# One round of row maxima for a cross block, one context store, and merge transfers on ScalarE's queue

**Profiler page.** How to read it: one execution, slowest core, us unless ns; L and a number is a source line. 1 busy time by engine, 2 the same in 40 slices (tenths; PEclk the granted TensorE clock), 3 DMA queues, 4 the chain that set the end, 5 groups by cost and what they waited for, 6 DMA issues and landing times.

```text
span 2722.9 us, 55574 instructions
## 1 busy us (share of the span) xinstructions
PE 2592.7 (95%) x19774; PEld 1871.0 (69%) x19774; DVE 1772.4 (65%) x4435; ACT 1510.7 (55%) x2471; POOL 658.4 (24%) x650
## 2 busy tenths in 40 slices
PE   7789999999999999989999999999999999999987
PEld 5557777777776766656677777776776777777766
DVE  4467656755765565777675767675776777677741
ACT  1335566566565554445666666655655555655562
POOL 2013212212222222212222222222332232323220
PEclk9889999999999987888999999999999999999988
DMA  6344334334334454545343434343334343434310
GB/s 201 117 132 131 117 103 146 101 103 139 108 102 131 150 183 138 175 159 166 109 153 102 146 114 148 113 142 112 116 118 153 101 144 98 135 108 147 94 62 16
DMA packets 317577, 342.69 MB, mean 126 GB/s; under 512 B 90874, under 2 KB 208474, under 8 KB 316988
## 3 DMA queue, kind: packets, MB, share of 16 engines
q1 hardware_dynamic: 284860, 292.06, 34.5%
q10 hardware_dynamic: 32256, 47.07, 4.8%
q0 software_dynamic: 192, 0.01, 0.0%
HBM read 203.42 MB, written 118.31 MB: 118 GB/s over the span
## 4 chain that ended last, share of the span: by engine, by line
PE 76%; DVE 12%; SPq 3%; issue 3%; DMA 3%; ACT 2%; POOL 0%; ACTq 0%; DVEq 0%; POOLq 0%
PE gen L1342 12%; PE gen L1351 11%; PE gen L1238 11%; PE gen L1204 11%; PE gen L1322 10%; DVE row_max L1671 5%; PE score L1296 4%; PE score L1251 3%; PE score L1280 3%; PE score L1266 3%; PE score L1302 3%; PE gen L1213 3%; DVE xhat L1586 1%; DVE max_tok L1686 1%; DVE stats L1574 1%
## 5 line engine op out<-in xcount | busy, mean ns | idle before, releaser
L1489 ACT ACTIVATE probs<-score 128x1024 f32<-128x1024 f32 (+1 forms) x576 | 572.3, 1027 | 331.0 <-PE score L1296 216.1
L1671 DVE TENSOR_REDUCE row_max<-score 128x4 f32<-128x1024 f32 (+1 forms) x640 | 648.5, 1044 | 139.8 <-PE score L1280 95.6
L1342 PE MATMUL gen<-xnT,w_w1M 128*128 128x256 f32 x1536 | 374.3, 393 | 2.2 <-ACT xnT L1429 2.2
L1351 PE MATMUL gen<-w_w2M,hT 128*128 128x256 f32 x1536 | 354.7, 385 | 3.0 <-ACT hT L1513 3.0
L1342 PEld LDWEIGHTS gen<-xnT,w_w1M 128*128 128x128 f32 x1536 | 284.9, 193 | 65.1 <-issue 18.2
L1351 PEld LDWEIGHTS gen<-w_w2M,hT 128*128 128x128 f32 x1536 | 286.5, 191 | 56.9 <-issue 18.3
L1523 POOL TENSOR_TENSOR rstd<-var_eps,minus_half 128x2 f32<-128x2 f32 x160 | 112.4, 703 | 864.2 <-DVE var_eps L1580 863.9
L1531 POOL TENSOR_TENSOR xnT<-xnT,xhat 128x512 f32<-128x512 f32 x112 | 142.5, 1272 | 597.0 <-DVE xhat L1700 578.3
L1498 ACT COPY oT<-gen 128x512 f32<-128x512 f32 x224 | 132.0, 589 | 218.6 <-PE gen L1322 210.8
L1429 ACT ACTIVATE xnT<-gen,mod_all 128x256 f32<-128x256 f32 x288 | 147.0, 568 | 181.3 <-PE gen L1213 180.0
L1720 DVE TENSOR_TENSOR xhat<-gen,gate 128x256 f32<-128x256 f32 (+1 forms) x112 | 60.1, 537 | 228.0 <-PE gen L1351 154.8
(11 more groups left out here) (160 smaller groups left out, 4131.0 us busy)
## 6 DMA issues: line engine op xcount, KB each, us to landing
q_stack<-parts_scratch SPq DMA_DIRECT2D x336, 256.0 KB
parts_scratch<-parts ACTq DMA_DIRECT2D x160, 256.0 KB, 2.5
parts_scratch<-parts SPq DMA_DIRECT2D x160, 256.0 KB, 2.6
k_self<-parts_scratch SPq DMA_DIRECT2D x144, 256.0 KB, 3.9
k_cross<-parts_scratch SPq DMA_DIRECT2D x192, 78.0 KB, 2.4
xnT<-oT SPq DMA_DIRECT2D x224, 64.0 KB, 1.8
x_scratch<-x SPq DMA_DIRECT2D x48, 256.0 KB, 3.3
x_in<-x_scratch SPq DMA_DIRECT2D x48, 256.0 KB, 2.8
```

What stands on the lines that cost most here:

```text
L1342: mm = pe.matmul(buf[:, i * S:i * S + S], w["M"]["w1"][:, fc, col:col + P], xnT[s][:, fc, :], start=fc == 0, stop=fc == FC - 1)
L1351: mm = pe.matmul(buf[:, 0:D], hT[:, j, c * P:c * P + P], w["M"]["w2"][:, j, :], start=j == 0, stop=j == FFC - 1)
L1489: act.activation(probs[st.probs][0:keys, :, :], score[st.fill.buf][0:keys, :, :].rearrange("p a (r q) -> p (a r) q", r=2), ACT.Exp, bias=k ...
L1671: dve.tensor_reduce(dst, src, AX_X, ALU.max).then_inc(max_done[b], 1)
```

**Old kernel.**

- time, median of 3 runs: 2713.38 us (2712.58 to 2728.46)
- the profiled execution's own time: 2724.64 us, span 2722.9 us
- mean granted clock of TensorE: 0.961 of full
- TensorE (matmul) busy: 2592.7 us, 95%
- VectorE busy: 1772.4 us, 65%
- ScalarE busy: 1510.7 us, 55%
- GpSimd busy: 658.4 us, 24%
- chain that ended last, by engine: PE 76%, DVE 12%, SyncE's queue 3%, issue 3%, DMA 3%, ACT 2%
- DMA packets of SyncE's and ScalarE's queues: 34.5% and 4.8% of 16 engines' span

**Reference program.**

```python
def _L1_xcond_ref(x_q, x_kv, t_vec, Wq, bq, Wkv, bkv, Wp, bp, Wss_q, bss_q, Wss_kv, bss_kv):
    xq = _ada_ln(x_q, t_vec, Wss_q, bss_q)
    xkv = _ada_ln(x_kv, t_vec, Wss_kv, bss_kv)
    q = (xq @ Wq + bq).reshape(B, Lq, nh, dh)
    kv = (xkv @ Wkv + bkv).reshape(B, Lkv, 2, nh, dh)
    k = kv[:, :, 0]
    v = kv[:, :, 1]
    scores = jnp.einsum('bqhd,bkhd->bhqk', q, k) / jnp.sqrt(jnp.float32(dh))
    attn = jax.nn.softmax(scores, axis=-1)
    out = jnp.einsum('bhqk,bkhd->bqhd', attn, v).reshape(B, Lq, H)
    return x_q + (out @ Wp + bp)

x = _L0_xcond_ref(x, cond_1024, ctx_1024, ...)
x = _L1_xcond_ref(x, ctx_1024, cond_1024, ...)
x = _L2_xcond_ref(x, cond_1024, ctx_1024, ...)
x = _L3_xcond_ref(x, cond_1024[:, None, :], ctx_1024, ...)
```

**Change tried.** In the cross blocks (`blk.whole` is false) `mx`, `sm` and `sd` exist once, for all heads, where they were once for each half; self blocks keep two. The order of the columns of the maxima changes with it (`columns_of`, `column`). The context's keys (`way` 2) are stored by one transfer of both parts on SyncE's queue, where the high part went by ScalarE's queue and the low part by SyncE's. The transfer of the odd heads (`sh`) of cross blocks is issued by ScalarE and no longer by SyncE. The planner's priorities `FIRST` and its constants `MARGIN` and `AGE` have other values, so that the order of all steps on all engines is another.

```diff
--- before.py
+++ after.py
@@ -103,8 +103,8 @@
 HOP = {"pe": 0.29, "act": 0.21, "dve": 0.14, "pool": 0.12, "sp": 0.1}
 TABLE = 1.28
 TRANSFERS = ("ldx", "ldc", "ldg", "stx", "zq", "sm", "sd", "sg", "sh", "ldw", "ph", "pw", "lh", "ll", "la", "ms")
-FIRST = {"ce": 15.3, "dv": 0.7, "ex": -9.3, "ge": 5.3, "hi": 11.9, "ldc": 8.9, "ldg": 13.3, "ldx": 13.4, "lh": -6.3, "ln": -5.3, "lo": 0.5, "mr": 2.3, "out": 3.8, "ph": -2.2, "pv": -6.8, "pw": 2.6, "qkv": -6.1, "rp": -8.7, "rt": -6.9, "sd": -0.6, "stx": 4.2, "up": -1.9, "ve": -10.0, "xT": -2.5, "xe": 8.2, "zq": 13.4}
-MARGIN, AGE, STAY = 1.4, 16, 4
+FIRST = {"S": 2.5, "ce": 15.3, "cl": 4.2, "dv": -3.6, "ex": -5.2, "ge": 15.3, "hi": 20.3, "ldc": 19.7, "ldg": 17.0, "ldx": 10.1, "lh": -6.3, "ln": -6.6, "lo": 8.1, "mr": 2.3, "mx": 5.7, "out": 3.8, "ph": -2.2, "pv": -6.6, "pw": 6.0, "qkv": -6.1, "res": -10.1, "rp": -1.8, "rt": -6.9, "sd": 9.4, "sg": -3.1, "sh": 10.2, "sm": 4.1, "stx": 6.3, "up": -0.1, "ve": -10.0, "xT": -2.5, "xb": -13.1, "xe": 8.4, "zq": 6.6}
+MARGIN, AGE, STAY = 1.38, 15.7, 4
 ISSUE = {"ldw": 2.5, "la": 0.5, "ms": 0.4, "zq": 0.55, "lh": 1.27, "ll": 0.63, "sm": 0.56, "sd": 0.53, "sg": 1.08, "sh": 0.53}
 TILES = {"S": "rows", "ST": "rows", "W": "columns"}
 SWITCH = {("whole", "rows"): 0.095, ("rows", "whole"): 0.095, ("rows", "columns"): 0.095, ("columns", "rows"): 0.1,
@@ -177,7 +177,7 @@
     if name == "lo" and blk.rope:
         gives += ("turned",)
     if name in ("ph", "pw"):
-        gives += ("parts",)
+        gives += ("parts",) if blk.whole or j == 0 else ("parts", "parts")
     if name == "qkv" and j == 1:
         takes += ("own",) if blk.whole else ("cross",)
     if name == "zq":
@@ -328,7 +328,9 @@
             low = add("lo", j, "dve", [high], None if blk.rope else fill)
             none = add("zq", j, "sp", [xe]) if j == 0 else None
             before = () if blk.whole or j == 0 else self.ends.get((slot, "context"), ())
-            loads = [add("lh", j, "sp", [add("ph", j, "act", [high, *before]), none]), add("ll", j, "sp", [add("pw", j, "sp", [low, *before]), none])]
+            stored = add("pw", j, "sp", [low, *before])
+            ready = stored if not blk.whole and j else add("ph", j, "act", [high])
+            loads = [add("lh", j, "sp", [ready, none]), add("ll", j, "sp", [stored, none])]
             if not blk.whole and j:
                 self.ends[slot, "context"] = loads
             return loads
@@ -359,8 +361,9 @@
             maxima.append(add("mr", u, "dve", [rows], rows))
         spread = []
         for h in range(HALVES):
-            mx = add("mx", h, "dve", maxima[h * n:h * n + n])
-            spread = [add("sd", h, "sp", [add("sm", h, "sp", [mx])])]
+            if blk.whole or h == 0:
+                mx = add("mx", h, "dve", maxima[h * n:h * n + n] if blk.whole else maxima)
+                spread = [add("sd", h, "sp", [add("sm", h, "sp", [mx])])]
             for u in range(h * n, h * n + n):
                 columns = add("ST", u, "pe", spread)
                 exps.append(add("ex", u, "act", [columns], columns))
@@ -372,7 +375,7 @@
                 sums.append(add("W", g, "pe", own + [value] + sums))
             pv = add("pv", h, "act", sums, sums[0])
             gathered.append(add("sg", h, "sp", [pv]))
-            placed.append(add("sh", h, "sp", [pv]))
+            placed.append(add("sh", h, "sp" if blk.whole else "act", [pv]))
         scaled = add("nm", 0, "pool", [add("dv", 0, "dve", gathered)] + placed)
         out = add("out", 0, "pe", [scaled])
         return add("res", 0, "dve", [out] + ready_x, out)
@@ -461,7 +464,7 @@
                 took, wants = st.cost + switch(st),  {"ex": "exp", "ge": st.blk.gelu}.get(st.name)
                 if wants and wants != table:
                     table, took = wants, took + TABLE
-                busy[eng] = now + (took if eng != "sp" and st.name != "ph" else ISSUE.get(st.name, 0.43))
+                busy[eng] = now + (took if st.name not in TRANSFERS else ISSUE.get(st.name, 0.43))
                 events.append((busy[eng], None))
                 events.append((now + took + HOP[eng], st))
             if started:
@@ -938,6 +941,10 @@
 
             return rows_ready[st.j][st.slot], 16 * (2 * st.nth_part - 1)
 
+        def columns_of(st):
+
+            return slice(st.j, PAIRS, FC) if st.blk.whole else slice(0, PAIRS)
+
         def rows_placed(st):
 
             return rows_ready[st.j][st.slot], 16 * 2 * st.nth_part
@@ -962,7 +969,8 @@
 
         def wait_parts(eng, st):
 
-            eng.wait_ge(*stored_high(of(st, "ph", st.j)))
+            if way(st) != 2:
+                eng.wait_ge(*stored_high(of(st, "ph", st.j)))
             eng.wait_ge(*stored_low(of(st, "pw", st.j)))
 
         def way(st):
@@ -1046,8 +1054,11 @@
                 def store_low(st):
                     n = width(st)
                     sp.wait_ge(*lo_finished(of(st, "lo", st.j)))
-                    if way(st) == 2 and st.nth_way > 1:
-                        sp.wait_ge(*placed_before(st))
+                    if way(st) == 2:
+                        if st.nth_way > 1:
+                            sp.wait_ge(*placed_before(st))
+                        sp.dma_start(parts_dram[st.slot, 2, :, :, 0:n], parts_of(st).bitcast(F32)[:, :, 0:n]).then_inc(low_stored[2][st.slot], 16)
+                        return
                     sp.dma_start(parts_dram[st.slot, way(st), :, 1, 0:n], parts_of(st).bitcast(F32)[:, 1, 0:n]).then_inc(low_stored[way(st)][st.slot], 16)
 
                 def rows_of(st):
@@ -1068,7 +1079,10 @@
                         before = of(st, "qkv", 1).prior["own" if way(st) == 1 else "cross"]
                         if before is not None:
                             sp.wait_ge(weighed, before.nth_all)
-                    sp.wait_ge(*stored_high(of(st, "ph", st.j)))
+                    if way(st) == 2:
+                        sp.wait_ge(*stored_low(of(st, "pw", st.j)))
+                    else:
+                        sp.wait_ge(*stored_high(of(st, "ph", st.j)))
                     src = parts_dram[st.slot, way(st), :, 0, 0:width(st)].rearrange("(i e) k -> e i k", i=PAIRS // FC)
                     for part in ((1, 2), (1, 3), (1, 3))[way(st)]:
                         sp.dma_start(rows_of(st)[part:P:4], src).then_inc(parts_placed[way(st)][st.slot], 16)
@@ -1094,10 +1108,10 @@
 
                 def place_maxima(st):
 
-                    s, h, pairs = st.slot, st.j, PAIRS // HALVES
+                    s, h = st.slot, st.j
                     sp.wait_ge(*maxima_stored(of(st, "sm", h)))
-                    src = max_dram[s, h].rearrange("(g n) k -> g n k", n=PAIRS)[:, h * pairs:(h + 1) * pairs]
-                    sp.dma_start(queries_of(st)[0:P:32, h:PAIRS:FC, :].bitcast(F32), src).then_inc(rows_ready[h][s], 16)
+                    src = max_dram[s, h].rearrange("(g n) k -> g n k", n=PAIRS)[:, columns_of(st)]
+                    sp.dma_start(queries_of(st)[0:P:32, columns_of(st), :].bitcast(F32), src).then_inc(rows_ready[h][s], 16)
 
                 def place_sums(st):
                     s, h, buf = st.slot, st.j, of(st, "pv", st.j).buf
@@ -1283,7 +1297,7 @@
 
                 def score_columns(st):
                     s, blk, u = st.slot, st.blk, st.j
-                    h, queries = u // (blk.uses // HALVES), queries_of(st)
+                    h, queries = u // (blk.uses // HALVES) if blk.whole else 0, queries_of(st)
                     keys = k_self[own(st)] if blk.whole else k_cross[cross_of(st)]
                     pe.wait_ge(*rows_placed(of(st, "sd", h)))
                     buf = fill_scores(st)
@@ -1415,9 +1429,12 @@
 
                     n = width(st)
                     act.wait_ge(hi_done, of(st, "hi", st.j).nth_all)
-                    if way(st) == 2 and st.nth_way > 1:
-                        act.wait_ge(*placed_before(st))
                     act.dma_start(parts_dram[st.slot, way(st), :, 0, 0:n], parts_of(st).bitcast(F32)[:, 0, 0:n]).then_inc(high_stored[way(st)][st.slot], 16)
+
+                def place_heads(st):
+                    s, h, buf = st.slot, st.j, of(st, "pv", st.j).buf
+                    act.wait_ge(*moved(of(st, "pv", h).fill))
+                    act.dma_start(atT[s][1:P:2, h, :], oT[buf][1:P:2, 0, :]).then_inc(heads_placed[buf], 16)
 
                 def modulated(st, out, buf, pair, width, stride):
 
@@ -1461,6 +1478,8 @@
                         ins.then_inc(gen_moved[st.fill.buf], 1)
                     elif st.name == "ph":
                         store_high(st)
+                    elif st.name == "sh":
+                        place_heads(st)
                     elif st.name == "hi":
                         high = by_chunk(st, parts_of(st)[:, 0, :])
                         if blk.rope:
@@ -1664,23 +1683,24 @@
                     dve.wait_ge(*score_filled(st.fill))
                     if st.blk.whole:
                         src = score[b][:, :, :].rearrange("p h (c k) -> p h c k", c=TC)
```

(13 more changed lines are left out.)

**After the run.** Run time went down by 0.77%.

| | before | after |
|---|---|---|
| time, median of 8 runs each | 2714.77 us (2710.86 to 2728.46) | 2697.55 us (2688.98 to 2706.32) |
| ratio | 1 | 0.9923 (95% interval 0.9903 to 0.9942) |
| span of the profiled execution | 2722.9 us | 2700.0 us |
| TensorE busy, idle | 2592.7 us, 130.2 us | 2581.8 us, 118.2 us |
| mean granted clock of TensorE | 0.961 | 0.968 |

The changed kernel is 0.8% faster, about 17 us. The profiled execution of the kernel before took 2724.64 us, 10 us above its median, and that of the kernel after 2701.83 us, 4 us above; so the two spans differ by more than the medians do.

What follows compares the result with a forecast made beforehand. TensorE was taken to bound the kernel, so only idle time and low clock could return: 13 us of idle time and 10 us of clock, 2713 - 23 = 2690 us, range 2640 to 2730.

Steps and rivals of the forecast that it cites:

- only its idle time and a low clock can come back: Whole run: TensorE is busy 2592.7 of 2722.9 us with all matmuls kept, leaving 130.2 us idle and lost clock recoverable.
- 13 us of idle time: Cross-only layer, 800 to 1400 us: a third of TensorE's 40.1 us of idle time was expected back.
- 10 us of clock: Cross-only layer, 800 to 1400 us: time expected back from TensorE's higher granted clock, behind the recovered idle time.
- likeliest case: Whole kernel: faster by over 1%, chance 0.44.
- the case that it held almost as likely: Whole kernel: time within 1% of before, chance 0.41.
- nothing elsewhere: Outside 800 to 1400 us, the sum counted no gain.
- The missing clock of the stretch: TensorE's three windows from 800 to 1400 us: 64 us of clock not granted, of which less was expected back.
- 0.75 us a cross block: VectorE drops one rounding, two subtractions and one transpose per cross block, 48 us over 64 blocks.
- off TensorE's path: VectorE's 48 us of removed work was not to delay TensorE, except where row maxima wait in VectorE's order.
- that gap: First column scores wait for four row maxima rather than two, and larger transfers; other sequences in flight must fill in.
- 30 us on the slower side: Cross layer: later first columns and new order add 20 us idle and 10 us clock, ending at 2743 us; slower 0.15.
- no row prices them: Every engine's queue: the new priorities reorder it, with no profile row giving a price; no size given.

**Why the prediction was right in sign and size, and where its reasons were not.**

**Main cause.** The gain of 17 us (2714.77 to 2697.55 us) comes from the work that was removed, most of it the second round of maxima in each cross block, but only in an order of the queues that was planned for the new work. With all the removed work done again inside the new order the kernel took 2747.48 us, a ratio of 1.0101 against 0.9923: 48 us. The maxima alone put back gave 1.0079 (42 us of it), the two moved transfers alone 0.996 (10 us, little more than the noise). That the net is 17 us and not 48 us is because the new order with the old work, both halves of it done behind all four row maxima, is 27 us slower than before (1.0101 of 2715 us): the old order suited the old work better. Taken the other way round, the new work left in the old order is 150 us slower than before (1.0551), so the new order then brings back 167 us. What the removed work is worth depends on the order; that neither half of the change is a gain alone is shown.

**What bounds the kernel.** The prediction said that TensorE's matmuls stay, and that only its idle time and a low clock can come back. That held: idle time fell by 12.0 us, busy time of the same 19,774 matmuls by 10.9 us, with the mean granted clock at 0.968 against 0.961.

**How much.** The prediction took 13 us of idle time and 10 us of clock, 2690 us; the profiled spans differ by 12.0 + 10.9 us, and the timed medians by 17 us. The sum was near, and that was luck: its two terms were a guessed share of the idle time of one stretch and of the clock behind it, and they were not earned there, as the next paragraph shows. Its likeliest case, a gain of more than 1%, did not come; 0.8% lies in the case that it held almost as likely.

**Where.** It placed all of it between 800 and 1400 us, where the layer of cross blocks alone runs, "with nothing elsewhere". That step failed. Idle time fell there by 7 us (40.2 to 33.2 us), by 13 us behind 1900 us (37.0 to 23.7 us), and rose by 8 us in the windows from 300 to 800 and 1400 to 1900 us. The missing clock of the stretch (200 us times the share of full clock that was not granted, summed over its three windows) fell from 64 to 56 us, 8 us and not 10. The errors of place cancelled in the total.

**VectorE's work off the path.** The prediction counted 0.75 us a cross block, 48 us in all, and called it off TensorE's path except where row maxima wait. The size was too large: from the kernel before to the kernel after, VectorE's instructions on the maxima fell from 174.1 to 138.4 us, 35.7 us (those that are left are twice as wide), and VectorE as a whole by 24.6 us. And in the new order it was not off the path. With the maxima by halves put back in the new order VectorE was busy 42.2 us more, TensorE's idle time rose by 32.5 us and the time by 42 us, so in that order most of it reached the end of the kernel. TensorE's waits grew for the row maxima, the normalised rows and GpSimd's sums behind them alike, by 20.4 us together; that this is one delay passed on through VectorE's fixed order fits these rows, and is not shown step by step. How the 42 us divide between VectorE's instructions and the extra store and spread was not tried apart; and those runs do both halves behind all four row maxima, later than the kernel before did, so 42 and 48 us are what the old work costs at that place, not what it cost in the kernel before.

**Columns that wait for all four maxima.** The prediction said that other sequences must fill that gap, and named 30 us on the slower side if they do not. In the changed kernel the gap is filled: the wait is 0.5 us in all, where the kernel before had 3.0 us. Its order places the columns later: counted in the planned orders of TensorE, a cross block's first column scores stand 19 steps (median) behind its last row scores, where they stood 15 steps behind them. Without that move the mechanism is real and the price was far too low: with the work left out of the old order, TensorE waits 93.1 us for the spread maxima, and of the 150 us that this kernel is slower about 105 us are left, by subtraction, when the 45 us of the moved transfers in the old order are taken off.

**The new priorities.** The prediction said that no row prices them, and gave them no term in the sum. This is the step that was missing, and it could have been priced: the planner is a Python program in the kernel, and its own estimate of the length, from the costs that it assumes, is 2611 us for the kernel before and 2599 us for the one after, and 2620 to 2665 us for the four newly planned kernels that follow. The kernel before with nothing but two planner constants changed, the same steps in another order with 40 more table loads of ScalarE, took 2757.73 us (1.0151). The new work under the old priorities took 2775.66 us (1.0214), the old work under the new priorities 2764.45 us (1.0162), and the changed kernel planned with the maxima by halves 2774.43 us (1.0207). A wrong order cost 40 to 60 us here, two to four times the measured gain; the missing term did little harm because both orders, before and after, suit their work.

**Fewer table loads.** The prediction did not name them. The new order lets ScalarE load its function tables 114 times where it loaded them 164 times, 64 us at 1283 ns each. Nothing shows it to carry the gain: with the old work put back in the new order the loads stay at 114 and the kernel is slower than before, and TensorE's waits that ScalarE ended fell only from 17.0 to 15.4 us. No run varied the loads alone.

**The rules for reading.** The Trainium skill, "Perfetto Trace Analysis", Optimizing DMA Performance, Optimization Strategies, says to work on the engines that hold up an idle matmul engine. In the new order the runs agree: 42.2 us of VectorE, with a store and a spread a block, were worth 42 us. In the old order, less work on VectorE and SyncE's queue made the kernel 150 us slower: of the 101.9 us that TensorE idled more, 90.1 us were waits for the spread maxima, that is for where a step stood in the queue and not for how long it took.

**The moved merge.** Moving a transfer from SyncE's queue to ScalarE's gains about 10 us together with the single context store in the new order and loses 45 us with it in the old, where ScalarE waits 27.4 us in 45 places for its own copy before exponentials; how much of the 45 us that wait makes is not shown. The Trainium skill, "DMA: Bandwidth & Descriptors", Issuing engines are not separate DMA queues, states that transfers issued by ScalarE, SyncE or GpSimd run on the same 16 DMA engines and that spreading issues saves only the issuing engine's time. The traces do not speak against it: the two queues together kept the DMA engines busy 39.3% of the span in the changed kernel and 39.7% with only the two transfers put back (34.2% + 5.1%, 34.9% + 4.8%).

**What stays open.** No run shows how much of the 48 us the kernel before really paid, since an order fitted to the old work may hide some of it; and only two pairs of order and work that fit were run, the kernels before and after.

**What to carry to other kernels.**

Where every engine works through a fixed planned order, a change of the work and a change of the order can't be judged apart: here each half alone was 1.6% to 2.1% slower when planned anew, and both together 0.8% faster. Before a small gain is put down to removed work, measure what a change of the order alone does (here 1.5% for two constants of the planner), and keep the order fixed while the work is put back. One round for all in place of two rounds for halves saves instructions but starts its first user later, so the user has to be moved back in its queue, or it waits.

**What the runs showed of the hardware.**

A transfer that ScalarE issues right behind the copy that writes its source holds ScalarE for the copy's end, 0.61 us a time (27.4 us in 45 waits); where the planned order puts the issue later, in the changed kernel, such waits come to 1.7 us in all. In the kernel that idles most (232.1 us of 2856.8 us) the mean granted clock of TensorE was 0.944, against 0.968 in the changed kernel with 118.2 us of idle time, and its busy time for the same matmuls was 2624.7 against 2581.8 us. That is no rule over these kernels: with the maxima by halves put back in the new order TensorE idled 150.7 us at 0.971, and in the kernel before 130.2 us at 0.961. A load of ScalarE's function table took 1283 ns, and the planned order alone moved their number from 114 (the new order) to 204 (the old work with the two planner constants changed).
